# Statistics of y for the inner layer norm: from VectorE's bn_stats to ScalarE's accumulating passes

## The edit

For each tile, ScalarE passes twice over each of the eight 128x1024 chunks of YT, once with Identity and once with Square; the results go to the scratch tile SG and are not used, while the accumulator output writes the row's sum into YSUM. In the gate stage of tile 0 one chunk is summed behind each pair of gates; for tile 1 all eight stand behind the first group of tile 0's output projection. VectorE forms mean = sum/1024 and variance = sum of squares/1024 - mean^2 for four chunks at a time in three small operations, then goes on as before. The bn_stats and bn_aggr of y are gone, and the normalisation of tile 1's first half stands after the adds of chunk 3 instead of chunk 2. The declarations of YSUM (128 x 16, float32) and of the semaphore ysum_set are left out below.

```diff
@@ -598,6 +600,20 @@
                 a.activation(y, y, AF.Identity, scale=GAM[:, m:m + 1],
                              bias=BET[:, m:m + 1]).then_inc(aff_out, 1)
 
+        def y_sums(s, u, c):
+
+            if c == 0:
+                a.wait_ge(yt_set[u], 16 * KC * (s + 1))
+                a.wait_ge(h_out, ffn_no(4 * s + 1, 1, NM - 1, 1, NM))
+                if s or u:
+                    a.wait_ge(yn_set, (s * 2 + u) * NC)
+            for i, func in enumerate((AF.Identity, AF.Square)):
+                no = ((s * 2 + u) * NC + c) * 2 + i
+                if no >= 2:
+                    a.wait_ge(ysum_set, no - 1)
+                a.activation(SG[:, D * i:D * (i + 1)], YT[u][:, D * c:D * (c + 1)], func,
+                             accum_out=YSUM[:, NC * i + c:NC * i + c + 1]).then_inc(ysum_set, 1)
+
         def vq(s, u):
             for m in range(KC):
                 a.wait_ge(psum_full, full("v", s, u, m, 0))
@@ -621,12 +637,17 @@
                         refill(p0 + m // 2)
                 if u == 1 and m == 3:
                     affine(s, 1, 0)
+                if u == 0:
+                    y_sums(s, 0, m)
             if u == 1:
                 affine(s, 1, 1)
 
         def wo(s, u):
             a.wait_ge(psum_full, full("wo", s, u, 0, 0))
             refill(PAIRS * s + PAIR_BASE[f"wo{u}"])
+            if u == 0:
+                for c in range(NC):
+                    y_sums(s, 1, c)
 
         for s in range(SEQS):
             ffn(s, 0)
@@ -700,7 +721,15 @@
                 v.tensor_scalar(chunk(XS, c), chunk(X[u], c), MV[u][:, 2 * c:2 * c + 1],
                                 RS[u][:, c:c + 1], ALU.subtract, ALU.mult).then_inc(xs_set, 1)
 
-        def norm_y(u, h):
+        def norm_y(s, u, h):
+            v.wait_ge(ysum_set, (s * 2 + u) * 2 * NC + 8 * h + 8)
+            mv = MVY[:].rearrange("p (c two) -> p c two", two=2)[:, 4 * h:4 * h + 4, :]
+            step(v.tensor_scalar(mv[:, :, 0], YSUM[:, 4 * h:4 * h + 4], 1.0 / D, None, ALU.mult))
+            after_step()
+            step(v.tensor_tensor(RT[:], mv[:, :, 0], mv[:, :, 0], ALU.mult))
+            after_step()
+            step(v.scalar_tensor_tensor(mv[:, :, 1], YSUM[:, NC + 4 * h:NC + 4 * h + 4], 1.0 / D,
+                                        RT[:], ALU.mult, ALU.subtract))
             rstd(MVY, RSY, h)
             for c in range(4 * h, 4 * h + 4):
                 v.tensor_scalar(chunk(YT[u], c), chunk(YT[u], c), MVY[:, 2 * c:2 * c + 1],
@@ -799,26 +828,15 @@
 
         def attention(s):
             vq(s, 0)
-            v.wait_ge(yt_set[0], 16 * KC * (s + 1))
             for h in range(2):
-                moments(YT[0], MVY, 4 * h, 2)
-                moments(YT[0], MVY, 4 * h + 2, 2)
-                norm_y(0, h)
+                norm_y(s, 0, h)
             vq(s, 1)
             for c in range(NC):
                 wo_adds(s, 0, c)
-                if c == 1:
-                    v.wait_ge(yt_set[1], 16 * KC * (s + 1))
-                    moments(YT[1], MVY, 0, 2)
-                elif c == 2:
-                    moments(YT[1], MVY, 2, 2)
-                    norm_y(1, 0)
-                elif c == 4:
-                    moments(YT[1], MVY, 4, 2)
-                elif c == 5:
-                    moments(YT[1], MVY, 6, 2)
+                if c == 3:
+                    norm_y(s, 1, 0)
                 elif c == 6:
-                    norm_y(1, 1)
+                    norm_y(s, 1, 1)
             v.wait_ge(wo_add, att_no(s, 0, NC - 1, 1))
             for i in range(4):
                 moments(X[0], MV[0], 2 * i, 2)
```

More of the change, by code:

```diff
@@ L209, in build_program @@
     MVY = sb("MVY", [128, 2 * NC], F32)
+    YSUM = sb("YSUM", [128, 2 * NC], F32)
     RSY = sb("RSY", [128, NC], F32)
@@ L245, in build_program @@
     aff_out = sem("aff_out")
+    ysum_set = sem("ysum_set")
     h_out = sem("h_out")
```

## The computation

```python
# x = x + 0.5 * ffn(layernorm(x)); x = x + attn(layernorm(x)); x = x + 0.5 * ffn(layernorm(x))
q = (x @ Wq.T).reshape(B, S, NHEAD, HEAD_DIM)
v = (x @ Wv.T).reshape(B, S, NHEAD, HEAD_DIM)
state = _ema_scan(lam, v)                      # s[t] = lam * s[t-1] + v[t]
y = (q * state).reshape(B, S, D_MODEL)
mu = jnp.mean(y, axis=-1, keepdims=True)
var = jnp.mean(jnp.square(y - mu), axis=-1, keepdims=True)
y = (y - mu) * jax.lax.rsqrt(var + LN_EPS) * ln_gamma + ln_beta
gate = jax.nn.silu(x @ Wg.T)
y = y * gate
return y @ Wo.T
```

## Where the time went without the edit

| | |
|---|---|
| measured, 3 runs | 4976.68, 5342.72 (median), 5577.96 us |
| profiled execution | 4968.22 us; span 4966.6 us (8 cores 4964.4 to 4966.6 us, granted clock 0.995 to 0.996) |
| TensorE (PE) busy | 4874.6 us, 98% |
| VectorE (DVE) busy | 1873.8 us, 38% |
| ScalarE (ACT) busy | 626.9 us, 13% |
| chain that ended last | PE 98% |
| idle of PE by what ended it | transpose of the first normalised x 48.3 us, once; gating product on VectorE 35.7 us, four times |
| bn_stats of y (token-major) | 128x512 each, 64 on HW (tile 0) for 39.1 us |

### Profiler output for the unedited kernel

How to read it: one execution, slowest core, us unless ns; L and a number is a source line. 1 busy time by engine, 2 the same in 40 slices (tenths; PEclk the granted TensorE clock), 3 DMA queues, 4 the chain that set the end, 5 groups by cost and what they waited for, 6 DMA issues and landing times.

```text
span 4966.6 us, 62073 instructions; the slowest of 8 cores (4964.4 to 4966.6 us)
## 1 busy us (share of the span) xinstructions
PE 4874.6 (98%) x22528; PEld 2206.7 (44%) x22528; DVE 1873.8 (38%) x3808; ACT 626.9 (13%) x1027; POOL 59.6 (1%) x103
## 2 busy tenths in 40 slices
PE   6999999999999999999999999999999999999999
PEld 2444444444444444444444444444444444444444
DVE  2332574223233267322323326732232432672222
ACT  1111021111111102111111110211111111121111
POOL 1000000000000000000000000000000000000000
PEclk9999999999999999999999999999999999999999
DMA  9767564243434245324343425432434342544322
GB/s 194 126 101 149 132 149 123 77 127 94 127 94 94 77 96 130 106 77 127 94 127 94 94 77 118 107 106 94 111 111 110 94 94 77 132 109 101 93 93 72
DMA packets 453801, 534.66 MB, mean 108 GB/s; under 512 B 349824, under 2 KB 349824, under 8 KB 453248
## 3 DMA queue, kind: packets, MB, share of 16 engines
q10 hardware_dynamic: 82944, 332.44, 21.7%
q1 hardware_dynamic: 344400, 111.21, 13.3%
q0 software_dynamic: 26160, 87.04, 9.3%
HBM read 439.37 MB, written 60.82 MB: 101 GB/s over the span
## 4 chain that ended last, share of the span: by engine, by line
PE 98%; ACT 0%; SPq 0%; DVE 0%; DMA 0%; issue 0%; DVEq 0%; POOL 0%; ACTq 0%; POOLq 0%
PE BANK L463 67%; PE BANK L492 27%; PE BANK L527 5%; ACT HW L598 0%; SPq L358 0%; DMA X<-x 0%; DVE HW L763 0%; DVE BN L666 0%; DMA XN<-XS 0%; DVE X L749 0%; DVE XS L700 0%; DVE RT L691 0%; DVE MV L671 0%; POOL o L336 0%; DVEq L761 0%
## 5 line engine op out<-in xcount | busy, mean ns | idle before, releaser
L463 PE MATMUL BANK<-XN,RNG 128*128 128x512 bf16 x15360 | 3324.4, 379 | 48.3 <-DMA XN<-XS 48.3
L463 PEld LDWEIGHTS BANK<-XN,RNG 128*128 128x128 bf16 x15360 | 1503.5, 98 | 1862.3 <-issue 51.9
L492 PE MATMUL BANK<-HW 128*128 128x512 bf16 x6144 | 1331.3, 379 | 0.0
L732 DVE TENSOR_TENSOR HW<-SG,BANK 128x512 bf16<-128x512 bf16 x768 | 527.8, 687 | 1858.9 <-PE BANK L463 1852.8
L492 PEld LDWEIGHTS BANK<-HW 128*128 128x128 bf16 x6144 | 601.2, 98 | 724.9
L587 ACT ACTIVATE SG<-BANK 128x512 bf16<-128x512 f32 x768 | 458.5, 597 | 3435.9 <-PE BANK L463 3424.0
L749 DVE SCALAR_TENSOR_TENSOR X<-BANK,X 128x512 bf16<-128x512 f32 x512 | 354.1, 692 | 899.9 <-PE BANK L492 899.8
L527 PE MATMUL BANK<-RNG,HW 128*128 128x512 bf16 x1024 | 231.2, 389 | 35.7 <-DVE HW L763 35.7
L666 DVE BATCH_NORM_STATS2 BN<-X 128x6 f32<-128x512 bf16 x384 | 240.4, 678 | 14.2 <-DMA X<-x 13.5
L527 PEld LDWEIGHTS BANK<-RNG,HW 128*128 128x128 bf16 x1024 | 102.0, 100 | 164.2 <-issue 49.5
L618 ACT ACTIVATE GATE<-BANK 128x512 bf16<-128x512 f32 x128 | 74.9, 595 | 681.1 <-PE BANK L463 679.5
(11 more groups left out here) (30 smaller groups left out, 295.1 us busy)
## 6 DMA issues: line engine op xcount, KB each, us to landing
RNG<-wgu_b ACTq DMA_DIRECT2D x348, 512.0 KB, 3.7
HW<-wd_b ACTq DMA_DIRECT2D x116, 768.0 KB, 12.5
o<-X POOLq DMA_DIRECT2D x15, 2048.0 KB, 9.1
RNG<-wvq_b ACTq DMA_DIRECT2D x56, 512.0 KB, 3.5
RNG<-wgu POOLq DMA_DIRECT2D x36, 512.0 KB, 21.0
X<-x POOLq DMA_DIRECT2D x16, 1024.0 KB, 28.0
RNG<-wgt_b ACTq DMA_DIRECT2D x28, 512.0 KB, 4.1
RNG<-wo_b ACTq DMA_DIRECT2D x28, 512.0 KB, 4.9
```

The lines of the kernel that those rows point to most:

```text
L463: mm = t.matmul(out, w[:, 128 * k:128 * (k + 1)], XN[u][:, T * k + 512 * g:T * k + 512 * (g + 1)], start=(k == 0), stop=(k == KC - 1))
L492: mm = t.matmul(out, H[:, T * i + 128 * c:T * i + 128 * (c + 1)], WD[:, D * i + 512 * n:D * i + 512 * (n + 1)], start=(i == 0), stop=(i == ...
L732: v.tensor_tensor(H[:, T * m + 512 * g:T * m + 512 * (g + 1)], SG[:, o:o + 512], bank("up", f, hs, m, g), ALU.mult).then_inc(h_out, 1)
```

## Forecast, written ahead of the run

TensorE, busy 98% of the span, was taken to set the end. From 4,968 to 4,977 us before, less 18 (wait) to 29 us (with up to 11 of slow matmuls): likeliest 4,950 us, range 4,930 to 4,980.

## On the chip

New time over old: 0.9977, so close to no change.

The kernel after takes 4964.57 us (median of 12 runs, lowest 4954.42) against 4977.31 us before (12 runs, lowest 4968.9). The ratio is 0.9977, 95% interval [0.9967, 0.9987]: faster by about 11 us, where 4950 us, some 27 us less, was forecast.

A forecast was written before the change was run, and what follows sets the result against it.

The forecast's parts named there:

- The gain of the wait: TensorE's wait for VectorE's gating product, second output projection: falls from 9.28 to about 4.8 us per sequence, saving 18 us.
- ScalarE's price: 16 passes over 1024 elements per tile on ScalarE, estimated at 0.99 us each, 1.1 us with the accumulator.
- Slow matmuls behind the wait: 128 matmuls after the wait take 30.64 against 27.79 us; a shorter wait may save up to 11 us more.
- No stall, with 2 us to spare: First gate stage: VectorE starts the next scans near 642 us, TensorE's eight banks last until about 645, so no stall.

## Afterwards

### Why the prediction was right in direction and too large

**Main cause, as measured.** The kernel is faster because VectorE no longer computes tile 1's statistics between the output adds of tile 0, and so reaches the gating product of tile 1 about 4.7 us earlier in each of four sequences. TensorE's wait for it fell from 35.6 to 17.0 us on one and the same core. With tile 1's statistics alone on ScalarE the undisturbed cores take 4943.5 us, as with the whole change (4944.8) and against 4964.2 before; with tile 0's alone they take 4964.4. With ScalarE's sums in use but the bn_stats put back on VectorE, the waits return to 41.5 us and the cores to 4970.5. The new place of one normalisation, behind chunk 3 in place of chunk 2, is worth 1.3 us of the wait by itself.

**The gain of the wait: right.** The prediction replayed VectorE's chain (the adds at TensorE's pace, three small steps, root and scaling, moments of X0) and had the wait fall from 9.28 to about 4.8 us, 18 us in all. It fell to 4.2 to 4.4 us, 18.6 us in all. That only part of the removed work counts, because the adds come at TensorE's pace, was the step that mattered.

**ScalarE's price: right.** 0.99 us for a pass of 1024 elements, 1.1 us with the accumulator, was estimated. The pass took 1.04 us, and a separate read of the accumulator of 0.19 us starts before the pass ends: passes follow each other every 1.04 us. The page "ScalarE: Activation LUTs" of the Trainium skill, section "What ACT_TABLE_LOAD costs", gives 186 ns + 0.833 ns an element for immediate scale and bias, 1039 ns here; the trace agrees (1041 ns). No table load stood between SiLU, Identity and Square.

**Slow matmuls behind the wait: mis-sized.** Up to 11 us more was allowed for, on the ground that a shorter wait might spare the slow matmuls after it. It measured 1.8 us: after a wait of 4.2 to 4.4 us the stage still takes 29.2 to 29.5 us, against 27.79 us without a wait. The slow matmuls are TensorE at the lower of its two clocks: in the first of these stages the granted clock was 0.50 for 4 us and 0.70 for 2 us more behind a wait of 9.26 us, and still 0.50 for 2 us and 0.76 for 2 us more behind one of 4.37 us. Halving the wait did not halve this, let alone remove it. This step filled the upper part of the forecast gain.

**"No stall, with 2 us to spare": failed on some cores.** The scans of the first sequence's tile 1 now start behind ScalarE's sums. The forecast start was 642 us, and TensorE was to need the first bank back at 645. On the seven cores of the profiled execution that had no long stop ahead of it, they start between 639.8 and 643.7 us, and none stalls; but the bank is free only when the scan has ended, 1.27 us after its start, at 644.9 us on the tightest core. And the moment at which y of tile 0 lands was taken from one core. On other cores it landed 4 to 5 us later, and TensorE waited 1.75 us on a core of a repeat of the same kernel and up to 3.5 us where the old statistics had been added. The one-time stores of freshly cast weights stand in the same queue as the transposes of y in that stretch; that they are what delays y is argued and not shown. Over all kernels with tile 0 on ScalarE in every sequence 88 of 272 cores ended more than 3 us above their kernel's fastest tenth, over those with it on VectorE in every sequence 22 of 284. Putting only the first sequence's tile 0 back gave 12 of 60 late cores and a ratio to before of 0.996 [0.9944, 0.9975], beside 18 of 64 and 0.998 [0.9958, 1.0002] for the change unaltered. The intervals overlap, and on neither profiled execution of the kernel after did the slowest core wait for a scan: this wait delays single cores, and what it costs the chip is not shown.

**The slowest of eight cores.** The forecast subtracted one core's gain from the chip's time. The metric takes the worst core, and in both profiled executions of the kernel after the worst core had stood for 12 us, from 378 to 390 us in one and from 377 to 388 us in the other, in a stage ahead of any changed instruction: span 4960.1 us against 4943.8 for its neighbour. It stood until an instruction packet had come (at 388 to 389 us) that came between 351 and 379 us on every profiled core without the stop. Its excess of 16.3 us is this hole of 12.41 us, 2.5 us of slow matmuls behind it (the granted clock was 0.50 from 390.5 to 394.5 us) and some 1.5 us that it was late before. The kernel before has cores 13 to 18 us above the rest too (4977.9, 4979.6, 4982.5), though the cause of those was not traced. Whether the change makes such holes more frequent stays open: cores more than 8 us late were 10 of 76 after, 5 of 64 in its repeat, 3 of 120 and 5 of 116 before. Of the profiled cores, three of 24 in the three profiles with both tiles of every sequence on ScalarE stopped at this place and none of 40 in the five others; with one profiled execution for each kernel this can't tell a shifted DMA pattern from chance.

**In sum.** The change is worth 20.4 us on an undisturbed core, of which the chip keeps about 11 us (0.9977). The direction and the path were right. The forecast of 4950 us is 27 us under the median before: 18 us of the wait, which came, and 9 us of the slow matmuls, of which 1.8 came. The slowest core then lost some 9 us more, for which the sum had no term.

### To carry to other kernels

Work taken off an engine is worth what the next thing that TensorE waits for comes earlier by, so replay that engine's chain up to this wait, including where it is paced by TensorE; here some 11 us of tile 1's statistics a sequence bought 4.7. When a hand-off moves from an idle engine to one with a deadline, take the arrival of its input from the worst core and from the first iteration, where one-time transfers run, and not from a typical one. On eight cores forecast the slowest. And move only what a wait hangs on: moving tile 1 alone had all of the gain on undisturbed cores, and tile 0 had no wait to shorten.

### What the runs showed of the hardware

- TensorE can stop for 12 us in the middle of a matmul group, with no semaphore involved, and the trace points to a late DMA of its instructions: of 64 profiled cores 61 received an instruction packet of 0.02 MB between 351 and 379 us and did not stop, and three received none from 337 to 379 us and stopped with the same 22 matmuls of the stage left, for 12.41, 11.86 and 5.70 us; they went on 1.4 to 2.5 us after it had come. On the first of them q1 and q0 were busy from 388 to 389 us (47.5% and 20.9% of 16 engines) while transposes of x and loads of weights were under way. The Trainium skill, page "Runtime: NRT & Kernel Launch", section "Instruction fetch mechanics", says that a sequencer fetches its instructions in blocks of 16 KiB over a DMA queue of its own, and that crossing a block is "mostly hidden". The packet's size agrees; hidden it was not on these three cores. That the late packet is TensorE's own is inferred from its timing, as the trace does not name the engine of a packet.
- A wait of 4.2 to 4.4 us of TensorE cost 1.4 to 1.7 us more in the stage behind it, waits of 8.7 to 9.3 us cost 1.3 to 2.8 us (means 1.6 and 2.1). The granted clock accounts for it: behind the wait of 9.26 us it was 0.50, 0.50 and 0.70 in three stretches of 2 us, which is 2.6 us lost against full clock where the stage lost 2.5; behind 4.37 us it was 0.50 and 0.76, 1.5 us lost where the stage lost 1.4.
- Reading the accumulator is an instruction of its own, ACTIVATION_READ_ACCUMULATOR, 0.19 us, of which about 0.1 us overlaps the pass before it. The passes themselves do not overlap in such a row, one of 1.04 us starting every 1.04 us, while six affine ACTIVATEs without accumulator, 0.80 us each, took 4.32 us in a row, one every 0.70 us. So the read may cost about 0.1 us a pass; no run has the same passes without it.
